# Dense stages on seven token tiles instead of eight, each norm in two halves, fewer meetings, and early loads for the gate

**Trace summary.** One profiled execution on the slowest core, in us unless ns is written; L12 is line 12 of the kernel. 1 busy time (PEld: TensorE's weight loads), 2 busy tenths in 40 slices (PEclk: granted clock), 3 DMA queues, 4 the chain that ended last, 5 costly groups with the idle time before them and its releaser, 6 DMA issues.

```text
span 2530.3 us, 40523 instructions
## 1 busy us (share of the span) xinstructions
PE 2384.6 (94%) x15802; PEld 1893.7 (75%) x15802; DVE 1542.7 (61%) x4193; ACT 1259.6 (50%) x2132; POOL 583.9 (23%) x666
## 2 busy tenths in 40 slices
PE   7778999999999999789999999899999999999998
PEld 4646999999999765456666666455799999999975
DVE  3247777777777426566666666312777777777730
ACT  2135555555555223267777777211555555555521
POOL 0014344444342004200000000000434444434200
PEclk9889999999999999899999999999999999999999
DMA  8710111112110200010000000310011111211010
GB/s 276 207 43 19 44 40 56 44 41 56 41 44 13 85 19 1 13 37 26 25 26 26 25 14 1 119 34 1 19 43 40 56 44 41 56 40 44 13 51 15
DMA packets 36092, 116.18 MB, mean 46 GB/s; under 512 B 4598, under 2 KB 18526, under 8 KB 35534
## 3 DMA queue, kind: packets, MB, share of 16 engines
q1 hardware_dynamic: 33438, 101.30, 13.3%
q10 hardware_dynamic: 2464, 12.29, 1.9%
HBM read 112.66 MB, written 0.92 MB: 45 GB/s over the span
## 4 chain that ended last, share of the span: by engine, by line
PE 85%; DVE 9%; ACT 3%; DMA 1%; issue 1%; POOL 0%; ACTq 0%; SPq 0%; DVEq 0%; POOLq 0%
PE bank L868 19%; PE bank L855 17%; PE bank L880 11%; DVE n_scores L1631 5%; PE bank L1512 4%; PE bank L1499 4%; PE bank L1524 3%; PE bank L1740 3%; PE bank L1090 2%; PE bank L1073 2%; PE bank L691 2%; PE bank L1081 2%; PE bank L1750 2%; PE bank L512 2%; PE bank L1485 1%; PE bank L368 1%
## 5 line engine op out<-in xcount | busy, mean ns | idle before, releaser
L929 ACT CAST p_T_high<-bank 125x512 fp32r<-125x512 f32 x672 | 350.9, 595 | 515.5 <-PE bank L880 515.5
L1002 DVE TENSOR_TENSOR p_T_low<-bank,p_T_high 125x512 fp32r<-125x512 f32 x672 | 422.7, 685 | 258.2 <-ACT p_T_high L929 258.0
L968 DVE CUSTOM_DVE_ANT_0 scores<-bank,mask 128x500 f32<-128x500 f32 x672 | 418.2, 672 | 0.4 <-PE bank L855 0.4
L939 ACT ACTIVATE scores<-scores,row_max 128x1500 f32<-128x1500 f32 x224 | 353.5, 1578 | 9.8 <-DVE row_max L973 9.8
L868 PE MATMUL bank<-p_T_high,keys_nat_high 125*128 125x256 f32 (+1 forms) x1152 | 346.2, 301 | 1.7 <-ACT inverse L936 1.7
L868 PE MATMUL bank<-p_T_high,keys_nat_low 125*128 125x256 f32 (+1 forms) x1152 | 346.1, 300 | 0.0
L868 PE MATMUL bank<-p_T_low,keys_nat_high 125*128 125x256 f32 (+1 forms) x1152 | 345.9, 300 | 0.0
L880 PE MATMUL bank<-ident,scores 128*125 128x128 f32 x2688 | 332.0, 273 | 2.4 <-ACT scores L939 2.4
L880 PEld LDWEIGHTS bank<-ident,scores 128*125 128x125 f32 x2688 | 319.4, 188 | 5.7 <-ACT scores L939 5.7
L1631 DVE CUSTOM_DVE_ANT_0 n_scores<-bank,n_zeros 112x500 f32<-112x500 f32 x384 | 237.5, 675 | 126.9 <-PE bank L1499 126.9
L855 PE MATMUL bank<-keys_T_high,q_stage_high 128*128 128x500 f32 x672 | 281.1, 418 | 10.5 <-DVE q_stage_low L945 6.9
(11 more groups left out here) (197 smaller groups left out, 3234.0 us busy)
## 6 DMA issues: line engine op xcount, KB each, us to landing
ctx_T<-in_ctxT SPq DMA_DIRECT2D x32, 750.0 KB, 4.3
ctx_nat<-in_ctx SPq DMA_DIRECT2D x32, 672.0 KB
q_and_o<-in_ctxT SPq DMA_DIRECT2D x16, 750.0 KB, 9.8
n_ctx_T<-in_ctxT SPq DMA_DIRECT2D x16, 750.0 KB, 4.3
q_and_o<-in_ctx ACTq DMA_DIRECT2D x16, 672.0 KB
mask_bytes<-in_mask SPq DMA_DIRECT2D x32, 187.5 KB, 5.3
weights<-in_L_W SPq DMA_DIRECT2D x4, 1024.0 KB, 9.6
ctx_nat<-in_ctx SPq DMA_DIRECT2D x32, 78.0 KB
```

Source lines behind the costliest of these rows:

```text
L929: e.copy(PTs[0][g % 2][0:KP, 4 * c:4 * c + 4, lo:lo + 128], psum[3 + c][0:KP, :].rearrange("p (k r) -> p k r", k=4)).then_inc(s_eh, 1)
L939: e.activation(SB[s % 2], SB[s % 2], ACT.Exp, bias=mx[:, s % 4, 3:4], accum_out=mx[:, s % 4, 4:5]).then_inc(s_ex, 1)
L968: e.tensor_tensor_reduce(out=SB[u % 2][:, c * CHK:(c + 1) * CHK], in0=psum[c][:, 0:CHK], in1=mb[:, c * CHK:(c + 1) * CHK], scale=1.0, scal ...
L1002: e.tensor_tensor(low, psum[3 + c][0:KP, :].rearrange("p (k r) -> p k r", k=4), high.bitcast(F32), ALU.subtract).then_inc(s_el, 1)
```

**Starting point.**

| What | Value |
|---|---|
| Median of three runs | 2543.61 us (2537.76 to 2545.34) |
| Profiled execution, its own time | 2532.09 us |
| Profiled execution, span | 2530.3 us |
| TensorE (PE) matmul, busy | 2384.6 us (94%) |
| VectorE (DVE), busy | 1542.7 us (61%) |
| ScalarE (ACT), busy | 1259.6 us (50%) |
| GpSimd (POOL), busy | 583.9 us (23%) |
| Chain that ended last, share of PE | 85% |
| Chain that ended last, share of DVE | 9% |
| Mean granted TensorE clock | 0.978 |

**Computes.**

```python
# L0: gated memory attention
mp = ctx @ W_mem.T;  mc = softmax(x @ mp.T / 16) @ mp
x = rmsnorm(x + sigmoid(concat(x, mc) @ W_gate.T + b_gate) * mc) * norm_w
# L1, and again L3 with weights of its own: 16 heads of 64
q = layernorm(x) @ Wq / 8;  k, v = split(ctx @ Wkv)
x = x + tanh(g0) * (softmax(mask(q @ k.T)) @ v) @ Wo
x = x + tanh(g1) * gelu(layernorm(x) @ W1) @ W2
# L2: two experts (v, l), chosen per token by vm
h = rms_norm(x, ln_in_w);  q, k, v = split(where(vm, h @ v_qkv, h @ l_qkv))
ctx_ = causal_softmax(rope(q) @ rope(k).T) @ v          # 16 heads of 16
x = x + where(vm, ctx_ @ v_dense, ctx_ @ l_dense)
x = x + cross_attention(rms_norm(x) @ cq_w, ctx @ ckv_w) @ cdense_w   # 16 heads of 8
h = rms_norm(x)
x = x + where(vm, (silu(h @ v_gate) * (h @ v_up)) @ v_down, (the same with l))
```

**Modification.** The token axis loses its padding: 896 tokens in seven tiles, with a half of tiles 0 to 3 and one of tiles 4 to 6. Each norm runs its root, rows and transposes per half. The first half's transposes stand ahead of the last product of the stage before, the second half's among the first products of the stage after, and products are ordered by half of the tokens. Transposes of three tiles are 384 wide. Three of twelve meetings go. The gate loads are issued without the meeting ahead of them. The front of L2 projects by tile of 128 tokens and attends by pair of sequences (112 tokens), in 11 steps as before (`NT + 4` in place of `NT + 3`). The clearing of pads goes, and the output is stored by one DMA over 128 partitions in place of two over 56.

```diff
-NT = B * PAD // 128
+TOKENS = B * S
+NT = TOKENS // 128
+TILES = (range(0, 4), range(4, NT))
...
-    return arr[:, k, :].rearrange("p (b q) -> p b q", b=B)[:, HALF * half:HALF * half + HALF, 0:S]
+    return arr[:, k, HALF * S * half:HALF * S * (half + 1)]
+
...
+                self.q_norm.turn(0)
+
+            def plan(self):
+
+                self.q, self.absorbed, self.order = {}, {}, []
+                for half in range(2):
+                    for j in range(9):
+                        if (half, j) == (0, 5):
+                            self.q_norm.turn(1)
+                            self.order.append(("turn", 1))
                         if j < 8:
                             self.q[j, half] = prod.take(either())
-                    for half in range(2):
+                            self.order.append(("q", j, half))
                         for hh in range(2):
                             if j:
                                 self.absorbed[j - 1, half, hh] = prod.take(either())
-                self.value = {(j, half): prod.take(either()) for j in range(8) for half in range(2)}
-                self.wo = [prod.take("dve") for _ in range(NT)]
-                self.ff_norm = norm("layer", f"L{l}_ln_ff_g", f"L{l}_ln_ff_b", False)
-                self.up = {(j, half): prod.take("act") for j in range(8) for half in range(2)}
...
+                self.ff_norm = norm("layer", f"L{self.l}_ln_ff_g", f"L{self.l}_ln_ff_b", False)
+                self.wo = [prod.take("dve") for _ in range(NT - 1)]
+                self.ff_norm.turn(0)
+                self.wo.append(prod.take("dve"))
+                self.up = {}
+                for half in range(2):
+                    for j in range(8):
+                        if (half, j) == (0, 4):
+                            self.ff_norm.turn(1)
+                        self.up[j, half] = prod.take("act")
+                self.rope = prod.take("dve") if self.l == 1 else None
+                self.down = [prod.take("dve") for _ in range(NT - 1)]
+                self.next_norm = None
+                if self.l == 1:
+                    self.next_norm = norm("rms", "L2_ln_in_w", None, True)
+                    self.next_norm.turn(0)
+                self.down.append(prod.take("dve"))
 
         g1 = Gated(1)
-        in_norm = norm("rms", "L2_ln_in_w", None, True)
+        g1.plan()
+        in_norm = g1.next_norm
+        in_norm.turn(1)
         cross_norm = norm("rms", "L2_ln_post_cross_w", None, False)
-        cq_prod = [prod.take("dve") for _ in range(2)]
+        cq_prod = []
...
-        J = {"q0": 1, "l0": 2, "fused": 3, "l1q": 4, "l1": 5, "l2q": 6, "l2": 7, "l2post": 8, "mlp": 9,
-             "l3q": 10, "l3": 11, "l3ff": 12}
+        dn_prod.append(prod.take("dve"))
+        g3.plan()
+        J = {"q0": 1, "l0": 2, "l1q": 3, "l1": 4, "l2q": 5, "l2": 6, "l3q": 7, "l3": 8, "l3ff": 9}
...
-        def pe_transposes(e, on, n):
-            for (m, h, k), i in n.parts.items():
+        def pe_transposes(e, on, n, h):
+            for (m, k), i in n.parts[h].items():
                 bank_free(on, i)
-                for j in range(4):
-                    on.wait_ge(*n.rows[m][4 * h + j])
-                    x = e.transpose(bank(i)[:, 128 * j:128 * j + 128],
-                                    XN[:, m, 4 * h + j, 128 * k:128 * k + 128], ident)
+                for j, t in enumerate(TILES[h]):
+                    on.wait_ge(*n.rows[m][t])
+                    x = e.transpose(bank(i)[:, 128 * j:128 * j + 128], XN[:, m, t, 128 * k:128 * k + 128], ident)
...
+        def dve_rows(e, on, n, h):
+            ts = tiles_of(h)
+            on.wait_ge(*n.stat[TILES[h][-1]])
+            src, eps, scale = ((mean_var[:, ts, 1], 1e-5, 1.0) if n.kind == "layer"
+                               else (st[:, 3, ts], 1e-6, 1.0 / D))
+            e.tensor_scalar(st[:, 0, ts], src, scale, eps, ALU.mult, ALU.add).then_inc(s_row, 1)
+            on.wait_ge(*n.root[h])
+            e.reciprocal(st[:, 2, ts], st[:, 1, ts]).then_inc(s_row, 1)
+            on.wait_ge(*n.rstd[h])
...
@@ sp_l0_gate
-            on.wait_ge(s_join, ENGINES * J["l0"])
             w = s_w["l0b"]
             e.dma_start(w_memT, io["W_memT"]).then_inc(w, 16)
...
@@ sync
             sp_l0_gate(e, on)
+            on.wait_ge(s_join, ENGINES * J["l0"])
             sp_gated_a(e, on, 1)
...
@@ dve_l0_gate
+            for t in range(NT):
+                gate(t)
+                if 1 <= t <= 4:
                     square_sums(t - 1)
-            square_sums(NT - 1)
-            on.wait_ge(*sq_steps[NT - 1])
-            e.tensor_scalar(st[:, 0, :], st[:, 3, :], 1.0 / D, 1e-6, ALU.mult, ALU.add).then_inc(s_row, 1)
-            on.wait_ge(*l0_root)
-            e.reciprocal(st[:, 2, :], st[:, 1, :]).then_inc(s_row, 1)
-            on.wait_ge(*l0_rstd)
...
@@ pe_queries
-            pe_transposes(e, on, g.q_norm)
-            norm_out(on, g.q_norm)
+            norm_out(on, g.q_norm, 0)
             on.wait_ge(s_w[f"l{g.l}a"], 48)
-            for j in range(9):
-                for half in range(2):
-                    if j < 8:
+            for kind, *at in g.order:
+                if kind == "turn":
+                    pe_transposes(e, on, g.q_norm, 1)
+                elif kind == "q":
+                    j, half = at
+                    if (j, half) == (0, 1):
+                        norm_out(on, g.q_norm, 1)
...
@@ pe_gated
+            def onto_tokens(t, i, products, w):
+                for half in halves(t):
+                    emptied(products, half)
+                bank_free(on, i)
+                for j in range(8):
+                    x = e.matmul(bank(i)[:, 0:D], aoT[:, j, 128 * t:128 * t + 128], w[:, j, :],
+                                 start=(j == 0), stop=(j == 7))
+                x.then_inc(s_made, 1)
+
             on.wait_ge(wb, 48)
             for t, i in enumerate(g.wo):
-                bank_free(on, i)
-                for j in range(8):
-                    x = e.matmul(bank(i)[:, 0:D], aoT[:, j, 128 * t:128 * t + 128], g_wo[:, j, :],
-                                 start=(j == 0), stop=(j == 7))
-                x.then_inc(s_made, 1)
-            pe_transposes(e, on, g.ff_norm)
-            norm_out(on, g.ff_norm)
+                if t == NT - 1:
+                    pe_transposes(e, on, g.ff_norm, 0)
+                onto_tokens(t, i, g.value, g_wo)
+            norm_out(on, g.ff_norm, 0)
...
-        def pool_zero_pads(e, k):
-            e.memset(A.rearrange("p (x q) -> p x q", q=PAD)[:, 0:k * B, S:PAD], 0.0).then_inc(s_zeroed, 1)
-
-        g1.zeroed, mlp_zeroed, g3.zeroed = 2, 3, 4
-
...
+        PAIRS = B // 2
-        FRONT = NT + 3
+        FRONT = NT + 4
...
@@ pe_front, its loop
                 if s < NT:
-                    projections(s)
-                if 2 <= s < NT + 2:
+                    queries_keys(s)
+                if s == TILES[1][0] - 1:
+                    norm_out(on, in_norm, 1)
+                if s < PAIRS:
+                    values(s)
+                if s == 0:
+                    pe_transposes(e, on, in_norm, 1)
+                if 2 <= s < PAIRS + 2:
                     weights(s - 2)
-                if 1 <= s <= NT:
+                if 1 <= s <= PAIRS:
                     scores(s - 1)
-                if 2 <= s < NT + 2:
+                if s == PAIRS + 1:
+                    on.wait_ge(s_rot, 3 * NT)
+                    on.wait_ge(s_turned_out, NT)
+                    pe_transposes(e, on, cross_norm, 0)
+                if 2 <= s < PAIRS + 2:
                     sums(s - 2)
-                if s >= 3:
-                    dense(s - 3)
-            pe_transposes(e, on, cross_norm)
-            norm_out(on, cross_norm)
+                if s >= 4:
+                    dense(s - 4)
             on.wait_ge(s_w["l2a"], 48)
...
@@ sync, the store of the output
-            for par in range(2):
-                e.dma_start(out[par], X[64 * par:64 * par + S, :, :]).then_inc(s_out, 16)
-            on.wait_ge(s_out, 32)
+            e.dma_start(out, X).then_inc(s_out, 16)
+            on.wait_ge(s_out, 16)
```

More of the change, by code:

```diff
@@ L281, in build, with __init__, plan, turn @@
         class Norm:
[L282 to L297, removed]
+            def __init__(self, kind, g, bias, masked):
+                self.kind, self.g, self.bias, self.masked = kind, g, bias, masked
+                self.stat, self.var, self.root, self.rstd, self.mask = [], [], [], [], []
+                self.rows, self.parts = [[], []], [{}, {}]
+            def plan(self, h):
+                for _ in TILES[h]:
+                    self.stat.append(stat_steps.step(2 if self.kind == "layer" else 1))
+                self.var.append(row_steps.step())
+                self.root.append(root_steps.step())
+                self.rstd.append(row_steps.step())
+                self.mask.append([row_steps.step() for _ in range(2)] if self.masked else [])
```

(190 more changed lines are left out.)

470 lines of the change are left out of this document (228 added, 242 removed).

**Estimate beforehand.** TensorE, busy for 94% of the span, was taken to set the time. Work 31, waits 22, token load 10, clock 7 and meetings 2 sum to 72 us, so 2543.6 becomes about 2472 us, between 2445 and 2500 us.

**Outcome.** Run time went down by 2.7%.

The changed kernel takes 2476.02 us (median of four runs, 2470.28 to 2478.22), against 2544.48 us before: a ratio of 0.9732, 95% interval 0.9708 to 0.9756. The forecast was 2472 us. The profiled executions are 2532.09 and 2476.07 us, 56 us apart, while the medians are 68.5 us apart: the profiled execution of the kernel before was its fastest.

What follows compares the result with a forecast made beforehand.

Steps and rivals of the forecast that it cites:

- Less work: TensorE's products by tile of tokens: seven tiles for eight save 24 us, smaller groups an estimated 7 us more, so 31 us.
- The large groups: Output, feed-forward, down and query-key products on TensorE: an eighth of 188.2 us goes, 24 us.
- the small groups: Smaller TensorE groups by tile (gate, dense, transposes): an estimated 7 us less.
- Shorter waits at the norms: TensorE waits 34 us for rows of the seven norms; a third was expected to stay, giving 22 us.
- Early gate loads: The 10.6 us wait for the token load ahead of the gate goes almost wholly: 10 us.
- Clock: Granted clock falls to 0.59 in the first norm; shorter gaps give an estimated 7 us back over seven norms.
- Three meetings fewer: Dropping three meetings gives about 2 us.
- the front of L2 at nothing: Front of L2 keeps 11 steps, but pairs no longer coincide with tiles: nothing taken off or on.
- The way to a slower kernel: Fourteen half-norms each hold TensorE 8 us: waits 112 us in place of 34, about 2579 us; chance of slower 0.02.

**Why the forecast time came out, and which of its steps missed.**

The forecast was 2472 us, a gain of 72 us; measured were 2476.0 us, a gain of 68.5 us. The main cause is the work of the eighth tile: with its products alone put back the kernel took 2502.1 us, 26.1 us more. Next come the halves of the norms: with five of seven norms done whole again it took 2496.2 us, 20.1 us more. With the loads for the gate behind their meeting again it took 2482.3 us, 6.3 us more. All three undone gave 2529.2 us, 53.2 us more, so they add up, and 13.3 us more separate that kernel from the one before (2542.5 us). At the same granted clock 4 to 8 of these 13.3 us are left; no run splits them between the three meetings, the two norms around the front of L2, and the eighth tile in VectorE and ScalarE.

That the sum came within 4 us is in part luck. The three parts that were measured alone were forecast at 63 us and gave 52.5; all the rest was forecast at 9 us and gave 16.

- Less work, forecast 31 us: right in kind, too large by 5. The large groups fell by the eighth that was forecast (188.2 to 165.2 us). No slack took the rest up, as the norm waits were 12.4 us with the eighth products and 12.8 without. What was mis-sized is the estimate of 7 us for the small groups: of the 26.1 us the large groups account for 23. The transposes show how: put back, 18 of them cost 2.0 us, not the 3.8 us that an eighth of their former 30.5 us is, because that sum held many transposes at the low clock (half of them took 421 ns or more before, 272 ns in the changed kernel).
- Shorter waits at the norms, forecast 22 us with a third left: the waits fell from 34.1 to 12.8 us, by 21.3. Five norms whole again raised them to 26.4 us and the time by 20.1 us. The largest that is left is 8.1 us at the first norm, which follows the chain of the gate with no product to stand ahead of it; the norms of the two feed-forward parts wait for nothing.
- Early gate loads, forecast 10 us: the wait of 10.6 us went as forecast, and the time fell by less. The medians give 6.3 us, with intervals that overlap (0.9742 to 0.9805 of before with the meeting, 0.9708 to 0.9756 without). The traces first suggested that all was paid back, since the attention of L0 ended 8.7 us later. That explanation fell: with the meeting back it ended at 108.1 us in one kernel and at 118.0 us in another, and with the loads issued only after all context rows had landed it still ended at 114.2 us, the clock having fallen before the loads were issued, and the kernel took 2474.7 us. What sharing the DMA engines costs here is a wait of 2.0 us. Whether early loads make the early fall of the clock more frequent stays open.
- Clock, forecast 7 us back at the norms "with shorter gaps": this step failed in its place. The transposes did get some 7 us back, but low stretches stand in other work now. The first queries of L1 run at a granted clock of 0.50, and the first 33 us of the cross attention of L2 at 0.80 in place of 0.95, and that stage is 4.0 us longer. Over the span the clock was 0.977 against 0.978 in the profiled pair, so nothing came back there.
- The size of that term came near by luck. Over all executions with a clock on record the median was 0.974 before (fifteen) and 0.9785 in the changed kernel (eight). At the same 0.977 three executions of the one took 2537.2 to 2538.6 us and three of the other 2476.1 to 2478.9 us, 60 us apart and not 68.5. By this estimate some 8 us go with a higher clock. No run shows what raised it.
- The forecast had no term for the products that are not by tile. The query products, same in number and shape, went from 81.3 to 89.5 us, and most of it is not the clock: at a granted clock of 1.00 in both, those of one stage took 39.8 us before and 43.6 us in the changed kernel with five norms whole, 3.8 us more in each of two stages. Their order by half of the tokens and their layout without padding are new; no run tells which of the two it is.
- Three meetings fewer, forecast 2 us, and the front of L2 at nothing: not isolated. The front got 5.5 us shorter in the profiled pair, of which 4.2 us came back with the eighth products alone.
- The way to a slower kernel, each half-norm holding TensorE for 8 us: it did not happen. Three half-norms were waited for, for 8.1, 3.5 and 1.1 us.

The forecast had no row for what stood behind a shortened wait: ahead of the last part of L2 the weights' DMA now ends the wait (4.7 us), and the chain of waits of the changed kernel, followed back from its end, leads to that DMA.

**What to carry to other kernels.**

Where TensorE is busy for 94% of the span and stages take turns, padding removed from its products is gained in full (put back, it made TensorE busy for 23 us more and the kernel 26 us longer), and a norm cut in halves hides most of its wait if a product stands ahead of the first half's transposes and others behind them. When a wait is shortened, look at what runs just after it: it can inherit the low clock, and the next releaser, here a weight load, comes to light. A difference of under 10 us between two profiled executions of a kernel whose clock varies is not yet an effect; read it from medians, or from several traces, and compare executions at the same granted clock. Products whose count and shape a change leaves alone can still cost more after it: compare their groups too.

**What the runs showed of the hardware.**

The point at which the granted clock falls at the end of the L0 attention varied between executions of the same instructions: still 1.00 up to 110 us, down just before 105 us, or down by 95 us, and the stage's end varied with it between 108.1 and 118.3 us of a span of 2,500. After the same pause (busy for 3.3 to 3.4 of the 5 us up to 95 us) all three happened. Between executions of the kernel before, the mean granted clock went from 0.971 to 0.977 with 2548.38 to 2537.57 us.

The roots of the seven norms carry seven table loads of ScalarE, of 1283 ns each. The Trainium skill, ScalarE: Activation LUTs, section What ACT_TABLE_LOAD costs, states about 1283 ns for the load, with which the trace agrees, and some 1380 ns of drain beside it; by that figure a switch would be about 2.66 us. The chain of waits of the kernel before in order of time, at the last norm of L2 (start us, us, what):

```profile
1602.16 1.28 ACT L402
1603.45 0.22 ACT row_stats L402
...
1603.69 0.21 DVE row_stats L378
```

The load takes 1.28 us, the root starts 0.01 us after it and VectorE goes on 0.02 us after the root, so no second wait of that size stands behind the load in this chain: here the switch costs 1.28 us.
